# Scores in rows, probabilities turned by DMA transposes, low halves on VectorE: one change to a two-layer cross-attention kernel

## The chip, the cores and the metric

The kernel runs on the 8 cores of one Trainium2 chip. Each core computes two of the 16 batches of the output. Layer 0's attention is computed by every core for all batches (its router chooses tokens over all of them), so no core waits for another. The metric is the device time of the slowest core in microseconds. The kernel before: 813.45 us, the median of 3 runs (813.18 to 899.36).

## The reference, cut to what matters

x is 16 batches of 56 tokens with 128 channels, the context 16 batches of 1500 rows with 128 channels. Four residual steps follow each other:

```
x = x + tanh(g_xattn[0]) * L0_attention(layernorm(x), ctx)     # 16 heads of 64, softmax over 1500 keys
x = x + tanh(g_ffn[0])   * L0_experts(layernorm(x))            # 8 experts, top 224 tokens each, over all batches
x = x + tanh(g_xattn[1]) * L1_attention(layernorm(x), ctx, mask)  # 16 heads of 8
x = x + tanh(g_ffn[1])   * L1_experts(layernorm(x))            # 8 experts, top 2 per token
```

The change is in the first step, whose attention is

```
scores = einsum('bhqd,bhkd->bhqk', q, k) / sqrt(64)
attn   = softmax(scores, axis=-1)
out    = einsum('bhqk,bhkd->bhqd', attn, v)
```

The kernel folds the key weights into the queries and the value weights into the output weights. So each of the 16 heads has queries of 128 channels that meet the raw context, and the probabilities meet the raw context rows too. Per batch that is a matrix of 896 query rows (16 heads by 56 tokens) against 1500 keys.

## The kernel before, in words

**Tiling.** The 896 query rows of a batch are 7 tiles of 128, 112 tiles in all. Batches are cut into units of 4 and 3 tiles (`UNIT_TILES`). Every product is made of bf16 halves: high by high, high by low and low by high (the helper `three`). The queries lie in `qo` (queries_outputs: high and low), the context as `cT_mem` and `cx_mem` (context_T with channels on partitions, context_rows with keys on partitions) with `cT_low` and `cx_low` as the low halves. Both are double buffered by batch. The first output of a unit overwrites its queries in `qo`.

**The loop before** has 384 steps, one for each unit and chunk of 125 keys (`CHUNKS`). A step makes the scores of a chunk transposed, keys on partitions (L546 to L548, three matmuls). VectorE adds minus the row's maximum, spread over partitions (L1398). ScalarE takes the exponential (L1043), and GpSimd makes the low half of the probabilities (L509). TensorE multiplies them with the context rows (L678, L679 with the high probabilities, L682 with the low ones). A column of ones in the context rows gives the sums of the probabilities.

**The maxima before** need a second pass. TensorE makes the scores once more in rows, in bf16 alone (L651). ScalarE copies them to SBUF (L1072), VectorE folds and reduces them (L1371, L1375, L1379), and a matmul with diagonals spreads them (L662). This runs `M_LEAD` = 24 steps ahead.

**The order** on every engine is written out by hand as one loop over `g`, with semaphores between engines. The engines are PE (TensorE), ACT (ScalarE), DVE (VectorE), POOL (GpSimd) and SP, whose queue starts every DMA. Beside the main work the loop holds the second half of the folded queries (`fold_query`), four weight folds, and two of the three token groups' projection, layer norm and router (`group`). The third group, the core's own tokens, is finished after the loop. GpSimd also makes the low halves of the next context in the loop (L491, L501).

**After the loop** come keys and values of layer 1, their mask rows and turned keys moved by DMA (L373 to L383), layer 0's search for its top tokens and experts beside them, then layer 1.

## Time and profile before

| what | value |
|---|---|
| median of 3 runs | 813.45 us |
| the profiled execution's own time | 813.25 us |
| its span, slowest core (core 4) | 811.1 us |
| all cores | 808.0 to 811.1 us, granted TensorE clock 0.964 to 0.968 |
| TensorE busy | 746.4 us, 92% |
| VectorE, ScalarE, GpSimd busy | 77%, 71%, 70% |
| loop's first scores, first work after its end | 56.07 us, 655.20 us |

The span runs from the first to the last instruction. A busy engine is one with an instruction in it. Matmuls overlap in the pipeline, so their durations add up to more than their cost, and the distance between two starts is what one costs. In a timeline the columns are start, duration, engine, line, operation, output<-input with shapes, and in brackets the idle time before it and what ended it. In the table of forms the columns are busy time, mean ns of one, and idle time before. In a table of windows they are busy time of each engine in the stretch (with its instructions), the granted clock, the DMA engines' busy share and the bytes moved in GB/s. SPq rows are the DMA queue's instructions, with the time that issuing took.

### The profile page before, as it was taken

What the parts mean: (1) busy time and instruction counts of PE and PEld (TensorE: products, weight loads), DVE (VectorE), ACT (ScalarE), POOL (GpSimd) and SP (SyncE); (2) the same over time, 40 slices, a digit from 0 to 9 for tenths busy, and PEclk for the clock granted to TensorE, in tenths of its full rate; (3) what the DMA queues carried; (4) which work ended last, traced back from release to release, by engine and by line L of the source; (5) the groups of instructions that cost most, each with busy time, mean ns of one, the idle gap of its engine ahead of it and who ended that gap; (6) DMA issues with size and microseconds to landing.
All of it is one profiled execution on the core that took longest, in us unless ns stands there. A gap on an engine that the chain in (4) does not pass through costs nothing.

```text
span 811.1 us, 18944 instructions; the slowest of 8 cores (808.0 to 811.1 us)
## 1 busy us (share of the span) xinstructions
PE 746.4 (92%) x7155; PEld 578.6 (71%) x7155; DVE 623.5 (77%) x1254; ACT 575.7 (71%) x1248; POOL 564.2 (70%) x698
## 2 busy tenths in 40 slices
PE   5889999999999999999998999999998979459987
PEld 4337777777777777777776777777776858338877
DVE  4689787788898788887679888888767757449943
ACT  2887887788878878887676888887867676425532
POOL 4608896879898898988566979889885741317810
PEclk9999999999999999999999999999999998659988
DMA  7300102020211102072102020110200058770000
GB/s 211 122 7 2 62 17 78 3 77 2 77 38 41 55 25 77 2 207 116 40 2 78 2 77 17 62 47 33 77 2 1 2 80 150 93 186 2 2 2 4
DMA packets 9143, 44.19 MB, mean 54 GB/s; under 512 B 1332, under 2 KB 1444, under 8 KB 8284
## 3 DMA queue, kind: packets, MB, share of 16 engines
q1 hardware_dynamic: 9052, 42.97, 19.3%
q8 instruction: 57, 0.93, 0.5%
q14 instruction: 34, 0.28, 0.1%
HBM read 38.49 MB, written 1.65 MB: 49 GB/s over the span
## 4 chain that ended last, share of the span: by engine, by line
PE 55%; POOL 16%; DVE 10%; ACT 7%; DMA 5%; issue 5%; SPq 3%; DVEq 0%; ACTq 0%
POOL work L509 10%; PE ps L546 7%; PE ps L548 6%; PE ps L547 6%; PE ps L682 6%; PE ps L651 5%; PE ps L678 5%; PE ps L679 5%; POOL context_T_low L491 4%; PE ps L893 3%; DMA queries_outputs<-k_rows 3%; SPq L373 2%; DVE work L1398 2%; POOL context_rows_low L501 2%; ACT work L1043 2%
## 5 line engine op out<-in xcount | busy, mean ns | idle before, releaser
L509 POOL TENSOR_TENSOR work<-work 125x512 bf16<-125x512 f32 (+1 forms) x384 | 365.1, 959 | 129.6 <-ACT work L1043 127.8
L1398 DVE TENSOR_TENSOR work<-ps,work 125x512 f32<-125x512 f32 (+1 forms) x384 | 237.8, 620 | 103.5 <-PE ps L548 96.3
L1043 ACT ACTIVATE work<-work 125x512 f32<-125x512 f32 (+1 forms) x384 | 218.2, 572 | 30.3 <-DVE work L1398 24.1
L678 PE MATMUL ps<-context_rows,work 125*128 125x129 bf16 x1344 | 201.5, 223 | 1.0 <-ACT outputs_scaled L1061 0.9
L679 PE MATMUL ps<-context_rows_low,work 125*128 125x129 bf16 x1344 | 199.0, 219 | 0.0
L679 PEld LDWEIGHTS ps<-context_rows_low,work 125*128 125x128 bf16 x1344 | 131.5, 98 | 33.6
L682 PE MATMUL ps<-context_rows,work 125*128 125x129 bf16 x1344 | 147.2, 221 | 4.8 <-POOL work L509 4.4
L678 PEld LDWEIGHTS ps<-context_rows,work 125*128 125x128 bf16 x1344 | 130.7, 97 | 24.7 <-issue 4.8
L651 PE MATMUL ps<-context_T,queries_outputs 128*128 128x500 bf16 x336 | 130.0, 387 | 9.4 <-ACT scores_for_maxima L1072 5.0
L546 PE MATMUL ps<-queries_outputs,context_T 128*125 128x512 bf16 (+1 forms) x384 | 136.2, 355 | 1.2 <-DVE work L1398 1.0
L548 PE MATMUL ps<-queries_outputs,context_T_low 128*125 128x512 bf16 (+1 forms) x384 | 135.6, 353 | 0.0
L547 PE MATMUL ps<-queries_outputs,context_T 128*125 128x512 bf16 (+1 forms) x384 | 135.3, 352 | 0.0
L1072 ACT ACTIVATE scores_for_maxima<-ps 128x500 bf16<-128x500 f32 x168 | 98.2, 585 | 48.6 <-PE ps L651 48.0
L1072 ACT ACTIVATE x_rows<-ps 128x500 bf16<-128x500 f32 x168 | 98.3, 585 | 48.4 <-PE ps L651 47.3
L682 PEld LDWEIGHTS ps<-context_rows,work 125*128 125x128 bf16 x1344 | 92.1, 96 | 9.8 <-POOL work L509 7.7
L491 POOL TENSOR_TENSOR context_T_low<-context_T 128x250 bf16<-128x250 f32 x90 | 71.7, 797 | 0.0
L547 PEld LDWEIGHTS ps<-queries_outputs,context_T 128*125 128x125 bf16 x384 | 52.9, 138 | 24.0 <-issue 1.3
L541 POOL TENSOR_TENSOR work<-work 125x448 bf16<-125x448 f32 (+1 forms) x46 | 39.0, 873 | 40.2 <-ACT work L1198 40.2
L548 PEld LDWEIGHTS ps<-queries_outputs,context_T_low 128*125 128x125 bf16 x384 | 52.0, 135 | 20.2 <-issue 0.4
L501 POOL TENSOR_TENSOR context_rows_low<-context_rows 125x258 bf16<-125x258 f32 x90 | 63.3, 704 | 0.0
L546 PEld LDWEIGHTS ps<-queries_outputs,context_T 128*125 128x125 bf16 x384 | 53.1, 138 | 7.3 <-DVE work L1398 3.4
L1371 DVE TENSOR_TENSOR x_rows<-x_rows 128x750 bf16<-128x750 bf16 x56 | 52.0, 929 | 1.6 <-ACT x_rows L1072 1.6
(289 smaller groups left out, 1127.6 us busy)
## 6 DMA issues: line engine op xcount, KB each, us to landing
context_rows<-in_ctx_rows SPq DMA_DIRECT2D x16, 755.9 KB
context_T<-in_ctx_T SPq DMA_DIRECT2D x16, 750.0 KB, 4.4
W<-in_W SPq DMA_DIRECT2D x2, 2048.0 KB, 21.1
queries_outputs<-mask_bias_and_ones SPq DMA_DIRECT2D x6, 375.0 KB
queries_outputs<-k_rows SPq DMA_DIRECT2D x6, 375.0 KB
M_N_split<-in_V SPq DMA_DIRECT2D x1, 2048.0 KB, 25.3
work<-in_w_fold SPq DMA_DIRECT2D x1, 1024.0 KB, 7.3
W<-in_w_fold SPq DMA_DIRECT2D x1, 1024.0 KB, 20.7
```

The source lines that it names most:

```text
L491: pool.tensor_tensor(cT_part(b % 2, 1, part), cT_mem[:, b % 2, part], cT_part(b % 2, 0, part), ALU.subtract).then_inc(sem("cT_lo"), 1)
L509: pool.tensor_tensor(prob_l[:, s % 3, 0:R], prob_f[:, s % 3, 0:R], high(prob_f[:, s % 3, 0:R]), ALU.subtract).then_inc(sem("p_lo"), 1)
L546: pe.matmul(dst, w(0), m(0), start=start, stop=False, skip_group_check=True)
L547: pe.matmul(dst, w(0), m(1), start=False, stop=False, skip_group_check=True)
L548: return pe.matmul(dst, w(1), m(0), start=False, stop=stop, skip_group_check=True)
L651: pe.matmul(bank(MX, BANKK), qo[:, 0, col + P * t:col + P * (t + 1)], cT_part(b % 2, 0, slice(BANKK * j, BANKK * (j + 1))), start=True, st ...
L678: pe.matmul(pv_out(u, i, CW), w, high_c, start=c == 0 and i % 2 == 0, stop=False, skip_group_check=True)
L679: pe.matmul(pv_out(u, i, CW), w, low_c, start=False, stop=False, skip_group_check=True)
L682: last = pe.matmul(pv_out(u, i, CW), prob_l[:, s % 3, P * i:P * (i + 1)], high_c, start=False, stop=c == KC - 1, skip_group_check=True)
L1043: act.activation(prob_f[:, s % 3, 0:R], shifted[:, s % 2, 0:R], ACT.Exp).then_inc(sem("exp_f"), 1)
L1072: act.activation(mxs[m // 3 % 2][:, BANKK * j:BANKK * (j + 1)], bank(MX, BANKK), ACT.Copy).then_inc(sem("mx_cp"), 1)
L1398: dve.tensor_tensor(shifted[:, s % 2, 0:R], bank(ST + s % 2, R, KP), minus_max[:, u % 2, 0:R], ALU.add).then_inc(sem("shifted"), 1)
```

## The change

The rows of scores become the only scores. A step of the loop is now one tile of 128 query rows against all 1500 keys:

- TensorE makes the scores in rows with all three products, 9 matmuls of 500 columns into three PSUM banks. Two sets of three banks alternate (`scores_of`).
- VectorE takes the maximum of 1500 PSUM columns in one reduction, with the sign changed, and a small operation after it (`maxima_of`).
- ScalarE takes the exponential from PSUM with the maximum as bias, and accumulates the row's sum (`exponentials`). A second instruction copies it to bf16 (`probabilities_high`).
- GpSimd makes the low half of a tile's probabilities, 1500 columns.
- SP turns both halves by a DMA transpose each, 128 rows by 1536 bf16 (`turned`, a ring of 3). 224 transposes in all.
- TensorE multiplies 12 chunks of 128 keys, with 36 matmuls of 128 columns as before, and without the column of ones.
- The low halves of the next context are made by VectorE, in 3 pieces of 500 and 3 of 512 columns. The context is loaded in those six pieces.
- The second pass for the maxima, the diagonals and their spreading are gone. Scaling the outputs moves from ScalarE to VectorE.
- The weights W2 and a part of W1 of layer 0's experts are loaded at the loop's end, since their space holds turned probabilities in the loop. Before, both were loaded inside it.

Of the scores, the queries' second half is now made inside the loop, and the first scores follow the first 11 heads of the first half.

```
+            for tau in range(TILES):
+
+                sp.wait_ge(sem("p_hi"), tau + 1)
+                if tau >= RING:
+                    sp.wait_ge(sem("pv_mm"), tau - RING + 1)
+                sp.dma_start_transpose(turned[tau % RING][:, 0], prob_rows[tau % 2][0]).then_inc(sem(f"turned_hi{tau % RING}"), 16)
+                sp.wait_ge(sem("p_lo"), tau + 1)
+                sp.dma_start_transpose(turned[tau % RING][:, 1], prob_rows[tau % 2][1]).then_inc(sem(f"turned_lo{tau % RING}"), 16)
+                piece = low_piece(tau, CT_LOAD)
...
+            sp.wait_ge(sem("pv_mm"), TILES - 2)
+            sp.dma_start(W2[:, 0:3], W2_d[:, 0:3]).then_inc(sem("ld_W2a"), 16)
+            sp.wait_ge(sem("pv_mm"), TILES - 1)
+            sp.dma_start(W2[:, 3:6], W2_d[:, 3:6]).then_inc(sem("ld_W2b"), 16)
+            sp.wait_ge(sem("pv_mm"), TILES)
+            sp.dma_start(W1[:, 4:7], W1_d[:, 4:7]).then_inc(sem("ld_W1b"), 16)
+            sp.dma_start(W2[:, 6:E], W2_d[:, 6:E]).then_inc(sem("ld_W2c"), 16)
...
+            for g in range(1 - LEAD, TILES):
+                tau = g + LEAD - 1
+                if tau < TILES:
+
+                    pool.wait_ge(sem("p_hi"), tau + 1)
+                    if tau >= 2:
+                        pool.wait_ge(sem(f"turned_lo{(tau - 2) % RING}"), 16 * ((tau - 2) // RING + 1))
+                    hi, lo = (rows[:, 0:NK] for rows in prob_rows[tau % 2])
+                    pool.tensor_tensor(lo, prob_f[tau % 2], hi, ALU.subtract).then_inc(sem("p_lo"), 1)
...
+            def scores(tau, pieces=range(3)):
+
+                b, t = divmod(tau, BT)
...
+                    if tau >= 2:
+                        pe.wait_ge(sem("exp_f"), tau - 1)
...
+                dst = scores_of(tau)
+                for j in pieces:
+                    if t == 0:
+                        pe.wait_ge(sem("cT_lo"), LOWS * b + j + 1)
+                    last = three(pe, dst[:, j, :], lambda a: qo[:, a, P * tau:P * (tau + 1)],
+                                 lambda a: cT_part(b % 2, a, slice(BANKK * j, BANKK * (j + 1))))
...
+                v = turned[tau % RING]
+                for a, ready in enumerate(("turned_hi", "turned_lo")):
+                    pe.wait_ge(sem(f"{ready}{tau % RING}"), 16 * (tau // RING + 1))
+                    for c in range(KC):
+                        n = LAST_KEYS if c == KC - 1 else P
+                        for low in range(2 - a):
+                            last = pe.matmul(bank(OT, C), v[0:n, a, c, :], cx_part(b % 2, low, slice(C * c, C * (c + 1)))[0:n],
+                                             start=a + c + low == 0, stop=a == 1 and c == KC - 1, skip_group_check=True)
...
+            def exponentials(tau):
+
+                act.wait_ge(sem("minus_max"), tau + 1)
+                if tau >= 2:
+                    act.wait_ge(sem("p_lo"), tau - 1)
+                act.activation(prob_f[tau % 2].rearrange("p (j k) -> p j k", k=BANKK), scores_of(tau), ACT.Exp,
+                               bias=m_neg[:, tau % 4:tau % 4 + 1], accum_out=sums[:, tau % 8:tau % 8 + 1]).then_inc(sem("exp_f"), 1)
...
+            def maxima_of(tau):
+
+                dve.wait_ge(sem("sc_mm"), tau + 1)
+                now = slice(tau % 4, tau % 4 + 1)
+                dve.tensor_reduce(m_raw[:, now], scores_of(tau), mybir.AxisListType.XY, ALU.max, negate=True).then_inc(sem("m_raw"), 1)
+                dve.wait_ge(sem("m_raw"), tau + 1)
+                r = rcol[:, tau:tau + 1]
+                dve.tensor_scalar(m_neg[:, now], m_raw[:, now], r, r, ALU.subtract, ALU.add).then_inc(sem("minus_max"), 1)
...
+            for g in range(-LEAD, TILES + 1):
+                if g >= 1:
+                    scale_outputs(g - 1)
...
+                if g + LEAD < TILES:
+                    maxima_of(g + LEAD)
+                if 0 <= g < TILES:
+                    side(2 * g)
+                piece = low_piece(g, CT_LOW)
+                if piece:
+                    context_T_low(*piece)
+                piece = low_piece(g, CX_LOW)
+                if piece:
+                    context_rows_low(*piece)
```

Three places of the order on the engines follow. The first is SP, whose queue starts every DMA, in the second and third batch. Before, two loads per batch stand alone:

```order
L360 DMA context_T<-in_ctx_T 128x1500 [waits st_mm]
L363 DMA context_rows<-in_ctx_rows 125x1548 [waits pv_mm]
L360 DMA context_T<-in_ctx_T 128x1500 [waits st_mm]
L363 DMA context_rows<-in_ctx_rows 125x1548 [waits pv_mm]
L360 DMA context_T<-in_ctx_T 128x1500 [waits st_mm]
```

Now (W, work and x_rows are the spaces that hold rows and turned probabilities):

```order
L377 DMA_TRANSPOSE W<-x_rows 128x12x128 [waits pv_mm,p_hi]
L379 DMA_TRANSPOSE W<-W 128x12x128 [waits p_lo]
L346 DMA context_T<-in_ctx_T 128x500 [waits sc_mm]
L377 DMA_TRANSPOSE W<-work 128x12x128 [waits pv_mm,p_hi]
L379 DMA_TRANSPOSE W<-work 128x12x128 [waits p_lo]
L346 DMA context_T<-in_ctx_T 128x500 [waits sc_mm]
```

Two transposes per tile stand in the queue, and in six of seven tiles a piece of the next but one context stands behind them.

The second place is VectorE in the middle of a batch. Before, the subtractions of the maximum alternate with the folds of the second pass:

```order
L1398 TENSOR_TENSOR work<-ps,work 125x512 [waits exp_f,st_mm]
L1371 TENSOR_TENSOR scores_for_maxima<-scores_for_maxima 128x750 [waits mx_cp]
L1398 TENSOR_TENSOR work<-ps,work 125x512 [waits exp_f,st_mm]
L1375 TENSOR_TENSOR scores_for_maxima<-scores_for_maxima 128x376 [waits dve_chain]
L1398 TENSOR_TENSOR work<-ps,work 125x512 [waits exp_f,st_mm]
L1379 TENSOR_REDUCE tile_score_maxima<-scores_for_maxima 128x1 [waits dve_chain]
```

Now:

```order
L1401 TENSOR_SCALAR outputs_scaled<-ps,reciprocal_sums 128x128 [waits rden,pv_mm]
L1456 RECIPROCAL reciprocal_sums<-probability_sums 128x1 [waits exp_f]
L1407 TENSOR_REDUCE tile_score_maxima<-ps 128x1 [waits sc_mm]
L1410 TENSOR_SCALAR minus_maxima<-tile_score_maxima,rcol 128x1 [waits m_raw]
L1298 TENSOR_TENSOR context_rows_low<-context_rows 128x512 [waits pv_mm,ld_cx02]
L1401 TENSOR_SCALAR outputs_scaled<-ps,reciprocal_sums 128x128 [waits rden,pv_mm]
```

A piece of a context's low half (L1298 here, L1289 for context_T) stands ahead of the scaling of the next tile's outputs.

The third place is TensorE at a unit's end, with the scores' matmuls and the turning of a finished unit's outputs (L718; L710 is the product with the context rows):

```order
L580 MATMUL ps<-context_T,queries_outputs 128x500 [waits exp_f]
L581 MATMUL ps<-context_T_low,queries_outputs 128x500
L582 MATMUL ps<-context_T,queries_outputs 128x500
L718 MATMUL ps<-ident,outputs_scaled 128x128 [waits pv_out]
L718 MATMUL ps<-ident,outputs_scaled 128x128 x3
...
L710 MATMUL ps<-context_rows,W 128x128 [waits turned_hi1,o_lo,pv_out]
L710 MATMUL ps<-context_rows_low,W 128x128
```

The product of a tile waits for its turned high halves and for the scaling of the tile before (`pv_out`), since both tiles' outputs use one PSUM bank.

## Rows read from the trace of the kernel before

**Rows 1.** The page, busy time of each engine.
```profile
PE 746.4 (92%) x7155; PEld 578.6 (71%) x7155; DVE 623.5 (77%) x1254; ACT 575.7 (71%) x1248; POOL 564.2 (70%) x698
```

**Rows 2.** Windows: the loop, and what follows it.
```profile
60.00:655.00 595.00, 581.85 (x5817) 455.94 (x5818) 486.86 (x915) 461.35 (x993) 487.29 (x564) 1.00 0.13 45
655.00:811.00 156.00, 120.31 (x1134) 100.46 (x1133) 98.25 (x246) 74.53 (x183) 54.17 (x61) 0.83 0.38 67
```

**Rows 3.** Timeline of TensorE in one step of the loop.
```profile
322.54 0.38 PE L651 MATMUL ps<-context_T,queries_outputs 128*128 128x500 bf16 x1
322.76 0.38 PE L546 MATMUL ps<-queries_outputs,context_T 128*125 128x512 bf16 x1
...
323.41 0.23 PE L678 MATMUL ps<-context_rows,work 125*128 125x129 bf16 x1
...
323.88 0.40 PE L682 MATMUL ps<-context_rows,work 125*128 125x129 bf16 x4
324.12 0.39 PE L651 MATMUL ps<-context_T,queries_outputs 128*128 128x500 bf16 x1
```

**Rows 4.** Timeline of TensorE, folded queries before the loop, and the first scores.
```profile
30.71 0.35 PE L546 MATMUL ps<-xn_split,M_N_split 128*128 128x448 bf16 x1
...
56.07 0.63 PE L546 MATMUL ps<-queries_outputs,context_T 128*125 128x512 bf16 x1
```

**Rows 5.** Timeline of TensorE at the loop's end.
```profile
654.85 0.52 PE L691 MATMUL ps<-ident,outputs_scaled 128*128 128x128 f32 x3
655.20 0.38 PE L546 MATMUL ps<-context_T,kv_split 128*128 128x500 bf16 x1
```

**Rows 6.** Groups by line and form: ScalarE, VectorE and GpSimd.
```profile
L1072 ACT ACTIVATE x_rows<-ps 128x500 bf16<-128x500 f32 x168 | 98.3, 585 | 48.4 <-PE ps L651 47.3 <-DVE tile_score_maxima L1379 0.3
...
L1043 ACT ACTIVATE work<-work 125x512 f32<-125x512 f32 x192 | 119.8, 625 | 18.3 <-DVE work L1398 15.3 <-PE ps L682 2.8
...
L1043 ACT ACTIVATE work<-work 125x384 f32<-125x384 f32 x192 | 98.4, 520 | 12.0 <-DVE work L1398 8.8 <-PE ps L682 3.0
...
L1505 DVE TENSOR_REDUCE mx<-ps 112x1 f32<-112x1000 f32 x16 | 19.1, 1195 | 14.3 <-PE ps L871 14.1
...
L1508 DVE TENSOR_REDUCE mx<-ps 112x1 f32<-112x500 f32 x16 | 10.7, 668 | 0.0
```

**Rows 7.** Timeline of VectorE: one fold of the maxima.
```profile
250.31 1.37 DVE L1371 TENSOR_TENSOR scores_for_maxima<-scores_for_maxima 128x750 bf16<-128x750 bf16 x1
```

**Rows 8.** Timeline of GpSimd in the same stretch, and one piece later.
```profile
250.23 1.04 POOL L509 TENSOR_TENSOR work<-work 125x512 bf16<-125x512 f32 x1 [0.53 <-ACT work L1043]
251.23 0.91 POOL L491 TENSOR_TENSOR context_T_low<-context_T 128x250 bf16<-128x250 f32 x1
...
329.18 0.60 POOL L491 TENSOR_TENSOR context_T_low<-context_T 128x250 bf16<-128x250 f32 x1
```

**Rows 9.** Line L1371 alone: shortest, median and longest in ns.
```profile
L1371 DVE TENSOR_TENSOR scores_for_maxima<-scores_for_maxima x56: 528/802/1373, 38.2 to 618.7; 128x750 bf16<-128x750 bf16 x56
```

**Rows 10.** Windows with DMA traffic: start, one context load, mask and key rows.
```profile
0.00:20.00 20.00, 11.40 (x62) 8.97 (x62) 8.80 (x35) 5.82 (x10) 9.52 (x51) 1.00 0.80 212
...
39.00:41.00 2.00, 1.76 (x9) 0.61 (x8) 1.86 (x5) 2.00 (x5) 0.00 (x0) 1.00 0.31 130
...
660.00:680.00 20.00, 15.79 (x98) 13.65 (x98) 14.07 (x45) 13.20 (x38) 5.26 (x5) 0.83 1.00 118
```

**Rows 11.** Timeline of SP's queue: a context load, and mask rows copied inside SBUF.
```profile
127.30 0.33 SPq L360 DMA_DIRECT2D context_T<-in_ctx_T  x1
...
658.38 7.64 SPq L373 DMA_DIRECT2D queries_outputs<-mask_bias_and_ones  x4
...
667.25 9.32 SPq L373 DMA_DIRECT2D queries_outputs<-mask_bias_and_ones  x4
```

**Rows 12.** The chain that ended last, after the loop: its longest DMA pieces.
```profile
679.07 14.33 DMA k_rows<-context_rows_low
...
696.40 21.08 DMA queries_outputs<-k_rows
```

More of the change, by code:

```diff
@@ L687, in transpose_outputs @@
             def transpose_outputs(u):
[L688 to L690 removed]
+                n, tau0 = unit(u)
+                pe.wait_ge(sem("pv_out"), tau0 + n)
+                for i in range(n):
                     last = pe.transpose(bank(OT)[:, P * i:P * (i + 1)], o_n[:, i, :], ident[:, :])
@@ L756, in _, with side @@
+            def side(hs):
+                if hs % 2 and hs // 2 in range(H):
+                    fold_query(H + hs // 2)
+                if hs in FOLD_AT:
+                    k = 4 + FOLD_AT.index(hs)
                     pe.wait_ge(sem("ld_vo"), 16)
@@ new lines, in group, with side @@
+                    act.activation(group_of(sig, i), bank(side_of(i), n), ACT.Exp, scale=-1.0).then_inc(sem("g_ez"), 1)
+            def side(hs):
+                if hs % 2 and hs // 2 in range(H):
+                    query_high(H + hs // 2)
+                if hs in FOLD_AT:
+                    fold(4 + FOLD_AT.index(hs))
+                for i, part, piece in group_parts(hs):
+                    group(i, part)
+            for g in range(1 - LEAD, TILES + 1):
+                ahead = g + LEAD - 1
+                if ahead < TILES:
+                    exponentials(ahead)
+                if g >= 1:
+                    side(2 * g - 1)
+                if g >= 1 and ended_unit(g - 1) is not None:
+                    outputs_high(ended_unit(g - 1))
+                if ahead < TILES:
+                    probabilities_high(ahead)
+                if 0 <= g < TILES:
+                    side(2 * g)
@@ L1425, in _, with outputs_low, side @@
+            def outputs_low(u):
+                n, tau0 = unit(u)
+                dve.wait_ge(sem("o_hi"), u + 1)
+                part = slice(P * tau0, P * (tau0 + n))
+                minus(qo[:, 1, part], bank(OT, P * n), qo[:, 0, part]).then_inc(sem("o_lo"), 1)
+            def side(hs):
+                if hs == MASK_AT:
                     dve.wait_ge(sem("ld_mask"), 16)
                     dve.tensor_scalar(mbias, mask_i, 0.0, MASKED, ALU.is_equal, ALU.mult).then_inc(sem("mbias"), 1)
-                if g == MASK_STEP + 6:
+                if hs % 2 and hs // 2 in range(H):
+                    dve.wait_ge(sem("mbias"), 1)
+                    query_low(H + hs // 2)
+                if hs in FOLD_AT:
+                    fold(4 + FOLD_AT.index(hs))
+                if hs == BIAS_AT[0]:
+                    dve.wait_ge(sem("ob_mm"), 1)
+                    dve.tensor_copy(ob_r[:, :], bank(LOOP_SIDE, C, 1)).then_inc(sem("ob_r"), 1)
+                if hs == BIAS_AT[1]:
+                    dve.wait_ge(sem("ob_T"), 1)
+                    dve.tensor_tensor(ob[:, :], bank(LOOP_SIDE, 1), small[:, BO:BO + 1], ALU.add).then_inc(sem("ob"), 1)
+                if hs == KEEP_AT:
```

571 lines of the change are left out of this document (240 added, 331 removed).

## The prediction, made before the changed kernel was run

> **What bounds the kernel now.** I read the page's busy times first. TensorE is busy 92% of the span, the others 70 to 77% [rows 1]. The table of windows then separates the loop from what follows it. Between 60 and 655 us TensorE is busy 581.9 of 595 us, at the full granted clock, while the DMA engines are busy 13% of the time [rows 2]. So the loop is TensorE's own work, and time leaves it only when matmuls leave. The timeline of TensorE gives their cost: from start to start, a scores matmul of 512 columns takes 0.217 us ((323.41 - 322.76) / 3), one of 500 columns 0.22 us, and a product of 129 columns 0.059 us ((323.88 - 323.41) / 8) [rows 3]. The first scores start at 56.07 us [rows 4] and the loop ends at 655.20 us [rows 5]. The last 156 us are another matter: the chain there runs through DMA pieces of 14.3 and 21.1 us [rows 12], with the DMA engines busy all the time in its first 20 us [rows 10].
>
> **TensorE's work after the change.** Per tile of 128 rows there are 9 scores matmuls and 36 products: 9 x 0.217 + 36 x 0.059 = 4.08 us, for 112 tiles 457 us. Before, a batch had 24 x 3 chunk matmuls, 21 for the maxima and 252 products. The 21 are gone, 4.6 us per batch (21 x 0.22) and 74 us in 16 batches. The scores and products themselves stay as many columns as they were. Still to be paid: turning the outputs, 0.117 us a tile (0.35 / 3) [rows 5], 13 us. The folded queries that follow the first scores: 21 heads of three matmuls of 448 columns, 0.57 us each, 12 us. Before, the 16 of the second half stood ahead of the loop. The projection of the two token groups in the loop is 16 heads x 3 x (0.19 + 0.147), the column cost of rows 3 scaled to 448 and 336 columns, 16 us. Folds, biases and layer-norm matmuls are some 5 us. The sum is 457 + 13 + 12 + 16 + 5 = 503 us.
>
> **The start.** Eleven heads now precede the first scores. The eleventh starts at 30.71 us [rows 4], so TensorE begins the loop's work at 31.3 us. Ahead of the first product stand, one after the other, the first scores, a maximum, an exponential, a copy, a low half and two transposes. TensorE has five tiles of scores and six heads for that time (13 us). At the end the same chain follows the last scores, against four products (8.5 us). I take 8 us of idle for both ends.
>
> **The other engines per tile.** ScalarE's 384 and 512 columns take 520 and 625 ns, 0.82 ns a column, and 500 columns from PSUM 585 ns [rows 6]. So 1500 columns are about 1.41 us, and the exponential and the copy together 2.8 us. VectorE's reductions of 500 and 1000 PSUM columns take 668 and 1195 ns [rows 6], 1.05 ns a column, so 1500 take 1.72 us. With the small operations (0.2 to 0.4 us each) and the pieces of context, it comes to 3 us. GpSimd takes 1.04 us for 512 columns and 0.60 us for 250 [rows 8], 1.68 ns a column, so a low half of 1500 is 2.70 us. All are under TensorE's 4.5 us (503 / 112). Two sets of three banks: scores 1.95, maximum 1.72, exponential 1.41 and some 0.6 us of hand-overs are 5.7 us per two tiles, again less than 9.
>
> **VectorE against GpSimd.** Here I see the main loss. The fold of maxima at L1371 takes 0.53 us at its shortest and 1.37 us at its longest [rows 9]. The long one started at 250.31 us [rows 7], when GpSimd had begun a 1.04 us low half at 250.23 [rows 8]. GpSimd's next piece then took 0.91 us instead of 0.60. The two engines thus exclude each other in such operations (two inputs in SBUF), each for the other's whole instruction. L1398, which reads PSUM, never shows this. GpSimd's instruction is now 2.70 us long and runs 60% of the time, and VectorE issues 90 context pieces (six per batch for 15 batches) with both inputs in SBUF. Behind each stands the scaling of a tile's outputs, and behind that TensorE's next product. A piece comes about when a product ends: 0.8 to 2 us of waiting, 0.6 us of its own, 0.4 us of scaling, 1.8 to 3.0 us in all. The next scores cover 1.95 us. So each piece costs TensorE 0 to 1.05 us. I take 0.55, the middle: 90 x 0.55 = 50 us. The ends are 0 and 95 us.
>
> **The transposes, the unknown.** No row of the trace has one. Each moves 128 x 1536 bf16, 0.393 MB. The fastest DMA traffic is a context load, 130 GB/s at a busy share of 0.31, so 419 GB/s or 0.94 us. The long loads at the start give 212 / 0.80 = 265 GB/s, 1.48 us. The slowest is the stretch of mask rows, 118 GB/s at a share of 1.00 [rows 10], 3.33 us. Copies inside SBUF exist in one place: two groups of 1.34 MB took SP's queue 7.64 and 9.32 us [rows 11], 159 GB/s, 2.48 us per 0.393 MB. I take 1.48 us, since transposes and loads both touch all 128 partitions and the mask copies only 16. With 0.22 MB of context per tile (0.84 us) that is 3.8 us per tile, hidden under 4.9 (TensorE's 4.5 and the losses). The ring of three tiles leaves a transpose some 9 us from its buffer's release to its use, so landing time is hidden as well. The ends, 0.94 and 3.33 us, are kept for the range.
>
> **After the loop.** The rest of the expert weights (1.31 MB) is now loaded behind the last product, ahead of the mask rows in the same queue: 5 us at 265 GB/s, of which 3 us pass anyway before the mask rows are issued (655.20 to 658.38) [rows 5, 11]. I add 3 us to the 156.
>
> **The sum.** 31 + 503 + 8 + 50, and the 13 us that TensorE idles in the loop today (595 - 582) [rows 2], which I keep for the layer norms inside it: the loop ends at 605 us instead of 655. With 159 us behind it the span is 764 us. The profiled execution took 813.25 us for a span of 811.1, and the median is 813.45, so 2 us are added: **766 us**, 6% faster.
>
> **Rivals.**
>
> *The transposes become the bound* (the other side). If a transpose takes what the copies inside SBUF took, 2.48 us, DMA needs 2 x 2.48 + 0.84 = 5.8 us per tile. Then the time is 45 (the first product) + 112 x 5.8 + 7 + 159 + 2 = 863 us. It decides from 2.25 us per transpose on: (811 - 211) / 112 = 5.36 us per tile, less 0.84, halved. For it: the copies inside SBUF are the nearest kind of traffic, their issue kept SP busy for about 2 us each where a plain load took 0.33 [rows 11], and SP issues every transpose in order. Against it: those copies write to 16 partitions, and traffic over 128 ran up to 419 GB/s. 
>
> *GpSimd and VectorE do not meet.* If the pieces fall between GpSimd's instructions, the 50 us go: 716 us. For it: before, the median fold lost only 0.27 us (802 against 528 ns) [rows 9]. Against it: the instruction it meets is 2.6 times as long. Chance 0.13.
>
> *The maximum's small operation waits for GpSimd too.* It reads SBUF, and all of ScalarE's and TensorE's next work hangs on it. In mid-batch the banks leave slack. At the 31 unit ends two tiles of scores follow each other, and TensorE waits up to 1.9 us more: 31 x 1.9 = 59, 825 us. For it: the chain is in order on three engines. Against it: it has one tensor input, not two. Chance 0.11.
>
> **Numbers.** The forecast has 0.48, for 725 to 800 us (transposes of 0.94 to 2.0 us, pieces of 0.15 to 0.9 us). What a measurement of this kernel can tell from no change is about 2%, 797 to 830 us. Faster by over 2%: 0.47 of the forecast, 0.13 of the second rival, 0.01 of the first, 0.61. Within 2%: 0.01 + 0.03 of the first + 0.07 of the third, 0.11. Slower: 0.24 + 0.04, 0.28. The range is 710 to 870 us: it leaves out 0.04 below and 0.14 above, the transposes between 2.5 and 3.33 us.
>
> **What would show it.** In the changed profile: the pitch of scores and products (0.217 and 0.059 us), and TensorE's busy time in the loop near 500 us. The time to landing of a transpose, and the DMA share: 0.8 in the loop by the forecast, near 1.0 or a busy SP queue by the first rival. TensorE's idle time ahead of products: behind VectorE's scaling by the forecast, behind a transpose by the first rival. Context pieces of up to 3 us on VectorE against 0.6 us if the engines do not meet. The small operation behind the maximum at 0.15 us, or up to 2.7 us. The forecast is wrong if a transpose takes over 2.2 us, or if TensorE's granted clock falls in the loop because of its waits.

## The result, and the profile after

The changed kernel takes **819.43 us** (median of 4 executions, 819.1 to 821.73), against 813.42 for the kernel before on the same chip. The ratio is 1.0081, with a 95% interval of 1.0058 to 1.0104. It is 0.8% slower, which is within the 2% that the forecast counted as no change, where 6% faster was forecast. Where a median and a ratio of a kernel below do not match, slow executions, most of them with one die at a lower granted clock, count in the median and not in the ratio. Its profiled execution has a span of 820.0 us on the slowest core; the other cores have 801.8 to 816.2 us.

The page of the changed kernel: span, busy times, and from the table of 40 slices the granted clock, the DMA share and the DMA traffic.

```profile
span 820.0 us, 16433 instructions; the slowest of 8 cores (801.8 to 820.0 us)
...
PE 684.4 (83%) x6643; PEld 484.1 (59%) x6643; DVE 616.4 (75%) x944; ACT 464.3 (57%) x608; POOL 416.4 (51%) x244
...
PEclk9998999999999899999999999998999898759998
DMA  7397999989999789979989989999787989760000
```

TensorE lost 62 us of work against [rows 1], yet the span grew, so some 70 us of waiting are new. The DMA engines, at 13% in the loop before [rows 2], are now at 0.94 in the loop. By the page of the profile alone the transposes look like the new bound. That reading is wrong, as the second experiment shows.

The start and the end of the loop on TensorE (start, duration, engine, line):

```profile
30.27 0.38 PE L580 MATMUL ps<-context_T,queries_outputs 128*128 128x500 bf16 x1
...
663.22 0.52 PE L718 MATMUL ps<-ident,outputs_scaled 128*128 128x128 f32 x3 [0.53 <-DVE outputs_scaled L1401]
663.57 0.38 PE L580 MATMUL ps<-context_T,kv_split 128*128 128x500 bf16 x1
```

The loop runs from 30.3 to 663.6 us. Before, it ended at 655.20 [rows 5], and 605 was forecast. What follows it takes 156.4 us, as before. So the loop is 59 us longer than forecast (663.6 for 605), and the rest of the span does not add to the miss. The window over the loop (busy time of each engine, then granted clock, DMA share and GB/s):

```profile
30.30:664.00 633.70, 543.23 (x5403) 369.44 (x5402) 503.39 (x651) 377.23 (x405) 341.38 (x112) 0.96 0.94 183
```

TensorE is busy 543 of 634 us and idle for 90. The groups on VectorE, GpSimd and TensorE say behind what (busy us, mean ns of one, then idle time before it and its releaser):

```profile
L1407 DVE TENSOR_REDUCE tile_score_maxima<-ps 128x1 f32<-128x1500 f32 x112 | 191.4, 1709 | 43.6 <-PE ps L582 43.4
L1298 DVE TENSOR_TENSOR context_rows_low<-context_rows 128x512 bf16<-128x512 f32 x45 | 94.8, 2107 | 0.0
L1289 DVE TENSOR_TENSOR context_T_low<-context_T 128x500 bf16<-128x500 f32 x45 | 88.8, 1973 | 0.0
...
L1410 DVE TENSOR_SCALAR minus_maxima<-tile_score_maxima,rcol 128x1 f32<-128x1 f32 x112 | 30.6, 273 | 4.1
```

```profile
L551 POOL TENSOR_TENSOR work<-work 128x1500 bf16<-128x1500 f32 x56 | 171.5, 3063 | 151.4 <-ACT work L1090 139.6 <-DMA W<-work 11.8
```

```profile
L710 PE MATMUL ps<-context_rows,W 128*128 128x128 bf16 x2464 | 243.4, 220 | 33.5 <-DVE outputs_scaled L1401 31.8 <-issue 1.5
...
L718 PE MATMUL ps<-ident,outputs_scaled 128*128 128x128 f32 x112 | 21.5, 314 | 48.7 <-DVE outputs_scaled L1401 48.7
```

The same context pieces by line: shortest, median and longest in ns.

```profile
L1289 DVE TENSOR_TENSOR context_T_low<-context_T x45: 616/2236/3421, 47.8 to 597.3; 128x500 bf16<-128x500 f32 x45
```

```profile
L1298 DVE TENSOR_TENSOR context_rows_low<-context_rows x45: 678/2355/3427, 67.2 to 622.7; 128x512 bf16<-128x512 f32 x45
```

The 90 pieces take 184 us on VectorE. At their shortest they would take 45 x 0.616 + 45 x 0.678 = 58 us. So 125 us, 1.4 us for each, is waiting inside the instruction. TensorE waits 80.5 us (31.8 + 48.7) for the scaling of outputs at L1401.

One such place, from the timeline of the changed kernel:

```profile
300.51 3.03 POOL L551 TENSOR_TENSOR work<-work 128x1500 bf16<-128x1500 f32 x1 [1.29 <-ACT work L1090]
...
300.97 3.11 DVE L1298 TENSOR_TENSOR context_rows_low<-context_rows 128x512 bf16<-128x512 f32 x1
...
301.31 0.38 PE L582 MATMUL ps<-context_T,queries_outputs 128*128 128x500 bf16 x1
...
304.01 0.34 DVE L1401 TENSOR_SCALAR outputs_scaled<-ps,reciprocal_sums 128x128 f32<-128x128 f32 x1
...
304.40 0.94 PE L718 MATMUL ps<-ident,outputs_scaled 128*128 128x128 f32 x4 [2.71 <-DVE outputs_scaled L1401]
...
305.13 0.62 PE L580 MATMUL ps<-context_T,queries_outputs 128*128 128x500 bf16 x1
...
305.55 0.62 PE L581 MATMUL ps<-context_T_low,queries_outputs 128*128 128x500 bf16 x1
...
308.05 0.38 PE L581 MATMUL ps<-context_T_low,queries_outputs 128*128 128x500 bf16 x1
308.26 0.38 PE L582 MATMUL ps<-context_T,queries_outputs 128*128 128x500 bf16 x1
```

GpSimd starts its low half at 300.51 and holds until 303.54. The piece starts on VectorE at 300.97 and ends at 304.08, about 0.54 us behind GpSimd's end, nearly a piece's own length. The scaling stands behind it, and behind the scaling TensorE idles for 2.71 us. This is the end of a unit, where TensorE has only three matmuls of scores (0.65 us, from 300.88 us on) to do between the product of the last tile and the turning of the outputs, which needs that scaling. In the middle of a unit it has nine. Of the 80.5 us of waits for the scaling, 48.7 stand at 28 unit ends, 1.74 us each. Over the whole loop 82 of the 90 pieces start while GpSimd's instruction runs, 1.37 us after its start on average. The Trainium skill has the waiting of the two engines as a rule ("SBUF — State Buffer", on the shared port pair): a VectorE instruction with two inputs in SBUF and a GpSimd instruction that reads SBUF exclude each other, whoever starts first, for the whole instruction. The trace agrees with that rule (3.11 us instead of 0.68).

The wait costs twice. The windows of these stretches (granted clock is the third number from the end):

```profile
301.70:304.40 2.70, 0.00 (x0) 0.00 (x0) 2.70 (x3) 0.99 (x2) 1.84 (x1) 1.00 1.23 164
304.40:308.00 3.60, 3.60 (x11) 1.70 (x12) 0.83 (x3) 1.94 (x2) 0.61 (x1) 0.53 1.02 175
308.00:312.00 4.00, 4.00 (x45) 2.80 (x43) 2.93 (x3) 2.03 (x3) 2.43 (x1) 0.99 1.13 235
```

After 2.7 us without a matmul the granted clock is 0.53, about the lower level of 1.2 GHz, for 3.6 us. The scores' pitch there is 0.42 us (305.55 - 305.13) instead of 0.21 (308.26 - 308.05). Then it is back at 2.4 GHz.

### The profile page after: what moved, and what is told of

The parts are those of the page before. It is cut to its first block, busy times and chain, and to the rows that moved or that the text cites. A ratio compares the mean times of both kernels' runs of the same rounds, so it can differ in the third digit from the quotient of the medians.

```text
span 820.0 us, 16433 instructions; the slowest of 8 cores (801.8 to 820.0 us)
## 1 busy us (share of the span) xinstructions
PE 684.4 (83%) x6643; PEld 484.1 (59%) x6643; DVE 616.4 (75%) x944; ACT 464.3 (57%) x608; POOL 416.4 (51%) x244
## 3 DMA queue, kind: packets, MB, share of 16 engines
HBM read 38.69 MB, written 1.65 MB: 49 GB/s over the span
## 4 chain that ended last, share of the span: by engine, by line
PE 47%; DVE 37%; DMA 6%; issue 4%; SPq 3%; ACT 2%; POOL 1%; DVEq 0%; ACTq 0%; POOLq 0%
DVE tile_score_maxima L1407 12%; PE ps L710 11%; DVE context_rows_low L1298 9%; PE ps L580 7%; DVE context_T_low L1289 7%; PE ps L582 7%; PE ps L581 7%; PE ps L930 3%; PE ps L718 3%; DMA queries_outputs<-k_rows 3%; DVE outputs_scaled L1401 2%; DMA k_rows<-context_rows_low 2%; PE ps L970 2%; PE ps L908 2%; SPq L415 2%
## 5 line engine op out<-in xcount | busy, mean ns | idle before, releaser
L710 PE MATMUL ps<-context_rows,W 128*128 128x128 bf16 (+1 forms) x2688 | 251.5, 221 | 33.5 <-DVE outputs_scaled L1401 31.8
L1080 ACT ACTIVATE work<-ps,minus_maxima 128x1500 f32<-128x1500 f32 x112 | 169.3, 1512 | 169.6 <-DVE minus_maxima L1410 168.6
L551 POOL TENSOR_TENSOR work<-work 128x1500 bf16<-128x1500 f32 x56 | 171.5, 3063 | 151.4 <-ACT work L1090 139.6
L710 PEld LDWEIGHTS ps<-context_rows,W 128*128 128x128 bf16 (+1 forms) x2688 | 210.5, 96 | 57.4 <-DVE outputs_scaled L1401 49.2
L551 POOL TENSOR_TENSOR W<-work,x_rows 128x1500 bf16<-128x1500 f32 x56 | 170.0, 3036 | 130.9 <-ACT x_rows L1090 108.4
L1407 DVE TENSOR_REDUCE tile_score_maxima<-ps 128x1 f32<-128x1500 f32 x112 | 191.4, 1709 | 43.6 <-PE ps L582 43.4
L710 PE MATMUL ps<-context_rows_low,W 128*128 128x128 bf16 x1344 | 166.7, 219 | 0.0
L580 PE MATMUL ps<-context_T,queries_outputs 128*128 128x500 bf16 x336 | 136.6, 406 | 4.8 <-ACT work L1080 3.8
L582 PE MATMUL ps<-context_T,queries_outputs 128*128 128x500 bf16 x336 | 135.7, 404 | 0.0
L710 PEld LDWEIGHTS ps<-context_rows_low,W 128*128 128x128 bf16 x1344 | 131.2, 98 | 7.0 <-issue 0.4
L581 PE MATMUL ps<-context_T_low,queries_outputs 128*128 128x500 bf16 x336 | 133.1, 396 | 0.0
L1298 DVE TENSOR_TENSOR context_rows_low<-context_rows 128x512 bf16<-128x512 f32 x45 | 94.8, 2107 | 0.0
L1289 DVE TENSOR_TENSOR context_T_low<-context_T 128x500 bf16<-128x500 f32 x45 | 88.8, 1973 | 0.0
L718 PE MATMUL ps<-ident,outputs_scaled 128*128 128x128 f32 x112 | 21.5, 314 | 48.7 <-DVE outputs_scaled L1401 48.7
L1401 DVE TENSOR_SCALAR outputs_scaled<-ps,reciprocal_sums 128x128 f32<-128x128 f32 x112 | 38.0, 339 | 31.2 <-PE ps L710 31.2
```

Source lines behind the costliest of these rows:

```text
L551: pool.tensor_tensor(lo, prob_f[tau % 2], hi, ALU.subtract).then_inc(sem("p_lo"), 1)
L580: pe.matmul(dst, w(0), m(0), start=start, stop=False, skip_group_check=True)
L581: pe.matmul(dst, w(0), m(1), start=False, stop=False, skip_group_check=True)
L582: return pe.matmul(dst, w(1), m(0), start=False, stop=stop, skip_group_check=True)
L710: last = pe.matmul(bank(OT, C), v[0:n, a, c, :], cx_part(b % 2, low, slice(C * c, C * (c + 1)))[0:n], start=a + c + low == 0, stop=a == 1 ...
L718: last = pe.transpose(bank(OT)[:, P * i:P * (i + 1)], o_n[:, i, :], ident[:, :])
```

## The experiments

Two theories stood at first. **Theory P**: VectorE's context pieces wait for GpSimd's 3.03 us instruction, and what stands behind them holds TensorE. **Theory D**: the transposes fill the DMA engines, and the loop goes at their pace. All ratios are against the kernel before, run beside on the same chip, with a 95% interval.

### Taking the pieces away

```diff
                 part = ...
+                if b == 1:
                     dve.tensor_tensor(cT_part(b % 2, 1, part), ...).then_inc(sem("cT_lo"), 1)
+                else:
+                    dve.sem_inc(sem("cT_lo"), 1)
```
and the same for the context rows.

> The 84 context pieces on VectorE from the third batch on are left out (the low halves of the context stay those of the first two batches), everything else stands. Theory P (VectorE's pieces wait for GpSimd's 3.03 us instruction, and the scaling behind them makes TensorE wait): the pieces took 184 us on VectorE and 81 us of TensorE's idle time stood behind the scaling; most of that goes, 740 to 765 us. Theory D (the DMA engines, at a busy share of 0.93 to 0.99 in the loop, bound it): above 800 us, with TensorE now waiting for turned halves.

Measured: 772.06 us, ratio 0.9487 (0.9435 to 0.9539). 47 us go with the pieces. That is far from Theory D's time, and 7 us above the range of Theory P, so something else holds this kernel as well. TensorE's waits for the scaling fall from 80.5 to 25.7 us. New waits appear on ScalarE, for transposes that have not yet freed the rows:

```profile
L1090 ACT ACTIVATE work<-work 128x1500 bf16<-128x1500 f32 x56 | 81.4, 1453 | 61.7 <-DMA W<-work 61.5
L1090 ACT ACTIVATE x_rows<-work 128x1500 bf16<-128x1500 f32 x56 | 81.4, 1453 | 49.0 <-DMA W<-x_rows 48.7
```

In the changed kernel these waits were 14 us. So the pieces had hidden something of the transposes.

### Taking half of the transposes away

```diff
-                sp.wait_ge(sem("p_lo"), tau + 1)
-                sp.dma_start_transpose(turned[tau % RING][:, 1], prob_rows[tau % 2][1])...
...
-    last = pe.matmul(bank(OT, C), v[0:n, a, c, :], ...
+    last = pe.matmul(bank(OT, C), v[0:n, 0, c, :], ...
```

> The 112 transposes of the low halves are left out, and the products of the low halves read the turned high ones (as many matmuls, and they still wait for GpSimd's low half). Theory P: 805 to 820 us, since nothing on VectorE or GpSimd changes. Theory D: the DMA work per tile falls from about 5.2 to 3 us and with it the time, to 740 to 770 us.

Measured: 819.11 us, ratio 1.0075 (1.005 to 1.0101), the changed kernel's time. It is inside Theory P's range. The window from 200 to 400 us, in the changed kernel and in this one:

```profile
200.00:400.00 200.00, 172.61 (x1735) 116.80 (x1736) 158.57 (x192) 116.84 (x122) 112.79 (x37) 0.95 0.97 188
...
200.00:400.00 200.00, 172.89 (x1792) 118.82 (x1790) 167.15 (x197) 120.68 (x126) 115.47 (x39) 0.98 0.62 119
```

The DMA share fell from 0.97 to 0.62 and the time did not move. Theory D falls for the kernel as changed. A share near 1 was no bound.

### Undoing one part, and splitting GpSimd's instruction

The third part of the change undone: the pieces are GpSimd's again.

```diff
 (GpSimd, behind its low half)
+                piece = low_piece(g, CT_LOW)
+                if piece:
+                    context_T_low(*piece)
 ... and the same for the rows; both taken out of VectorE's loop
```

> The third part of the change alone is undone: the 90 context pieces are made by GpSimd, behind its low half of the same step, and VectorE has none. Theory P: VectorE no longer waits for GpSimd; GpSimd has 3.03 + 0.8 x 1.1 = 3.9 us per tile, under the 5.4 of a tile: 745 to 780 us. Theory D: above 800 us.

Measured: 776.04 us, ratio 0.9498 (0.9435 to 0.9562). This is inside Theory P's range. The other two parts of the change are worth 5% then. The one small part, giving 90 instructions to VectorE instead of the less busy GpSimd, turned this into a loss.

GpSimd's low half in three instructions of 500 columns instead of one:

```diff
-    pool.tensor_tensor(lo, prob_f[tau % 2], hi, ALU.subtract).then_inc(sem("p_lo"), 1)
+    for k in range(3):
+        part = slice(NK // 3 * k, NK // 3 * (k + 1))
+        last = pool.tensor_tensor(lo[:, part], prob_f[tau % 2][:, part], hi[:, part], ALU.subtract)
+    last.then_inc(sem("p_lo"), 1)
```

> GpSimd makes the low half of a tile in three instructions of 500 columns instead of one of 1500, so that VectorE can come between. Theory P: a context piece waits for about 1 us at most, its mean falls from 2.04 to 1.1 to 1.3 us, TensorE's idle time behind the scaling falls by half or more: 765 to 795 us. Theory D: 815 to 825 us.

Measured: median 776.17 us, ratio 0.9397 (0.9358 to 0.9437), which is 765 us, the lower end of Theory P's range. Everything is still done, by the same engines, so it is the waiting of the pieces that costs, and not VectorE's own work on them. The pieces, by line:

```profile
L1292 DVE TENSOR_TENSOR context_T_low<-context_T x45: 664/1071/1646, 46.7 to 549.1; 128x500 bf16<-128x500 f32 x45
```

```profile
L1301 DVE TENSOR_TENSOR context_rows_low<-context_rows x45: 675/1144/1635, 67.2 to 574.8; 128x512 bf16<-128x512 f32 x45
```

The longest wait follows GpSimd's instruction: 3.43 us against 3.03 us of one instruction, 1.65 us against 1.13. Six instructions of 250 columns:

> GpSimd's low half in six instructions of 250 columns (0.6 us each by the row of 250 columns before) instead of one of 1500. Theory P (a context piece waits for the rest of one instruction of GpSimd): pieces of at most 1.2 us, mean under 0.9, but the time stays within 765 to 780 us, as with three instructions, if something else has become the bound, and comes to 745 to 765 us if the pieces still are. GpSimd's own fixed cost per instruction (about 0.05 to 0.2 us) makes its work 3.6 us per tile at most, under 5 us.

Measured: median 762.25 us, ratio 0.9329 (0.9267 to 0.9392), 760 us; in the profiled execution all cores have 744.3 to 751.5 us. The pieces and TensorE's window over the loop, which ends at 591 us here:

```profile
L1292 DVE TENSOR_TENSOR context_T_low<-context_T x45: 617/674/1174, 47.5 to 533.8; 128x500 bf16<-128x500 f32 x45
```

```profile
30.30:591.20 560.90, 517.07 (x5401) 361.10 (x5399) 385.86 (x651) 374.32 (x403) 452.49 (x672) 1.00 1.07 205
```

The time is in the range that was expected if the pieces still held the kernel. Now the median piece hardly waits (674 ns against 617 at the shortest). Against the changed kernel the loop is 72.8 us shorter (633.7 - 560.9). TensorE idles 47 us less, and its matmuls are busy for 26 us less (543.2 - 517.1), at a granted clock of 1.00 instead of 0.96. Of the scores and products, 160 start at some double pitch behind the one before in the changed kernel and 21 here, which makes 20 of the 26 us. So over a quarter of the difference between these two executions is the lower clock behind the waits, and not the waits. Three lengths of GpSimd's instruction (1500, 500 and 250 columns; mean piece 2.04, 1.08 and 0.81 us; 819, 765 and 760 us) order the time as Theory P asks, though the intervals of three and of six instructions overlap. This is the fastest complete kernel of the study, together with the one that also moves the pieces (below), 7% under the kernel before.

### Where a piece stands in VectorE's order

The pieces of the changed kernel, still against GpSimd's whole instruction, go right behind a tile's scaling instead of right ahead of the next one.

```diff
                     dve.reciprocal(rden[:, now], sums[:, now]).then_inc(sem("rden"), 1)
+                piece = low_piece(g, CT_LOW)
+                if piece:
+                    context_T_low(*piece)
 ... and the same for the rows; both taken out below side(2 * g)
```

> The kernel as changed, with VectorE's context pieces issued right behind the scaling of a tile's outputs instead of right ahead of the next one; they now stand ahead of the maximum of a tile. GpSimd's low half stays one instruction of 1500 columns, so the pieces wait as long as before. It asks whether the wait hurts by what stands behind it. Theory P (TensorE loses the time because the scaling, and its own turning of the outputs, stand behind the piece): TensorE's waits for the scaling go from 80 us to under 30 us; the maximum is now late instead, which two sets of banks cover in part: 770 to 800 us. Rival Q (VectorE's 125 us of waiting cost the same wherever they stand): 812 to 825 us, the waits move to the scores, behind ScalarE's exponential and the maximum.

Measured: 771.5 us, ratio 0.9484 (0.947 to 0.9498). On VectorE and TensorE:

```profile
L1289 DVE TENSOR_TENSOR context_T_low<-context_T 128x500 bf16<-128x500 f32 x45 | 73.8, 1641 | 0.0
L1298 DVE TENSOR_TENSOR context_rows_low<-context_rows 128x512 bf16<-128x512 f32 x45 | 66.7, 1482 | 0.0
```

```profile
L710 PE MATMUL ps<-context_rows,W 128*128 128x128 bf16 x2464 | 242.9, 220 | 22.5 <-DVE outputs_scaled L1401 20.3 <-issue 1.5 <-DVE queries_outputs L1259 0.6
...
L718 PE MATMUL ps<-ident,outputs_scaled 128*128 128x128 f32 x112 | 19.0, 287 | 19.6 <-DVE outputs_scaled L1401 19.5
```

Moving a few instructions by a few places gives 48 us. TensorE's wait for the scaling halves (80.5 to 39.8 us), where under 30 was expected. The experiment is not a clean one. I had assumed that the pieces would wait as long as before, but their waiting fell too, from 125 to 82 us (140.5 - 58), since at the new place they meet GpSimd less often: 62 of 90 start while its instruction runs, against 82. So position and number of meetings both changed, and their shares are not told apart. Rival Q, by which the time would not move, is refuted.

With six instructions as well:

> Six instructions of 250 columns for GpSimd's low half, and the context pieces behind the scaling instead of ahead of it. The pieces were still 0.79 to 0.83 us in split_six, with 13.5 us of waits of the products for the scaling. If this is all that is left to be had there: 755 to 765 us, at most 8 us under split_six (762.25). If the maximum behind the piece becomes late: 762 to 775 us.

Measured: 761.88 us, ratio 0.9338 (0.9296 to 0.9379), the same as six instructions alone. Both expectations allow this time. Once GpSimd's instruction is short, the place no longer changes the time by anything that can be measured.

Moving the scaling itself back to ScalarE, with three instructions on GpSimd:

```diff
 (ScalarE, ahead of exponentials(ahead))
+                if g >= 1:
+                    scale_outputs(g - 1)
+    act.activation(o_n[:, t, :], bank(OT, C), ACT.Copy, scale=rden[...]).then_inc(sem("pv_out"), 1)
```

> GpSimd's low half in three instructions of 500 columns, and in addition the scaling of a tile's outputs is done by ScalarE (0.37 us each before) instead of VectorE, so that no context piece stands ahead of it. Theory P2 (what is left of VectorE's waits still holds TensorE: 60 us behind the scaling in split_low_half): 745 to 765 us, TensorE's waits for the scaling under 25 us. Theory D2 (the DMA engines set the pace by now): 765 to 780 us, the waits move from the scaling to the transposes. Against both: ScalarE gets 40 us more work in a loop in which it waits for the transposes in order, so the scaling could stand behind such a wait: 780 to 800 us.

Measured: 769.16 us, ratio 0.9415 (0.935 to 0.9481), no different from three instructions alone (0.9397). TensorE's waits for the scaling stay (14.3 + 25.5 = 39.8 us, where under 25 was expected), now behind ScalarE, which waits for transposes in the same queue (69 us). The expectation of Theory P2 failed. The time is in the range of Theory D2.

### What the transposes cost

The transposes by themselves: behind the changed kernel's stored output, six transposes back to back, then six plain copies of the same 0.393 MB inside SBUF.

```diff
             sp.wait_ge(sem("stored"), 16)
+            for k in range(6):
+                sp.dma_start_transpose(turned[k // 2][:, k % 2], prob_rows[0][0]).then_inc(sem("bench"), 16)
+            sp.wait_ge(sem("bench"), 96)
+            for k in range(6):
+                sp.dma_start(turned[k // 2][:, k % 2]..., prob_rows[0][0]).then_inc(sem("bench"), 16)
```

> The kernel as changed; after its output is stored, SP issues six transposes of 128 x 1536 bf16 inside SBUF back to back, waits for all, and then issues six plain copies of the same size (0.393 MB) inside SBUF. It prices a transpose by itself. If a transpose costs the DMA engines 1.48 us as forecast, the six take about 9 to 11 us with the landing of the last; if the pace of the loop (3.3 us to landing, issues 1.3 to 1.9 us apart) is the engines' limit, 13 to 17 us; by 2.5 us each 15 to 18 us. The six plain copies: 6 to 10 us if they run at 265 to 419 GB/s. The whole is 20 to 40 us longer than the kernel as changed.

SP's queue, and windows of both stretches (DMA share and GB/s last):

```profile
816.78 9.96 SPq L434 DMA_TRANSPOSE W<-work  x6
828.97 4.36 SPq L437 DMA_DIRECT2D W<-work  x6
```

```profile
818.00:820.00 2.00, 0.00 (x0) 0.00 (x0) 0.00 (x0) 0.00 (x0) 0.00 (x0) 0.50 1.08 245
820.00:822.00 2.00, 0.00 (x0) 0.00 (x0) 0.00 (x0) 0.00 (x0) 0.00 (x0) 0.50 1.12 235
822.00:824.00 2.00, 0.00 (x0) 0.00 (x0) 0.00 (x0) 0.00 (x0) 0.00 (x0) 0.50 1.14 215
...
832.00:834.00 2.00, 0.00 (x0) 0.00 (x0) 0.00 (x0) 0.00 (x0) 0.00 (x0) 0.50 1.03 413
```

A transpose goes at some 232 GB/s, the mean of these three windows, 1.7 us each. The six with the landing of the last take 12.2 us (816.78 to 828.97), between the ranges that were expected for 1.48 us each and for the pace of the loop. A plain copy over all partitions goes at 413 GB/s, 0.95 us. The forecast's 1.48 us was 13% short, the estimate of 2.6 us from the Trainium skill's figure ("DMA: Bandwidth & Descriptors") was 50% long, and here the measurement decides. The same windows explain the page of the profile: while transposes run back to back the share reads 1.08 to 1.14, and a share above 1 can only mean that packets of one engine overlap in this count. In the loop with its context loads, (2 x 1.7 + 0.84) = 4.2 us a tile stand against a pace of 5.7 us (633 / 112) in the changed kernel and 5.0 (561 / 112) with six instructions.

Whether that is near enough to a bound to matter is a question for the removals. Without the low transposes, on top of three instructions, then of no pieces, then of six instructions:

> GpSimd's low half in three instructions of 500 columns, as before in split_low_half, and in addition the 112 transposes of the low half are left out (the products of the low part read the turned high half). It asks what bounds the kernel once the context pieces are cheap. Theory D2 (the DMA engines are the next bound, at a busy share of 1.03 to 1.16 in the loop of split_low_half): taking half of the transposes away frees the loop, 720 to 745 us, and ScalarE's waits behind a transpose's buffer go from 86 us to under 15. Theory E2 (the engines' own chain is the bound, TensorE 86% busy): 762 to 778 us, as split_low_half, with the DMA share near 0.6. Between the two: both hold TensorE in turn.

> The kernel as changed without 84 of VectorE's 90 context pieces and without the 112 transposes of the low half (the products of the low part read the turned high half). Each alone gave 772.06 us and 819.11 us. If the DMA engines are what holds the kernel at 772 once the pieces are gone (their share 1.10 to 1.18 there): 740 to 755 us, near the 754.7 us of three instructions without low transposes. If not: 765 to 772 us.

> Six instructions of 250 columns for GpSimd's low half, without the 112 transposes of the low half (the products of the low part read the turned high half). Beside split_six (762.25 us, 753 to 770 in the slowest core, cores 744 to 751 us in the profiled execution) it shows what the second transpose still costs: 745 to 752 us if only TensorE's work and a fixed rest are left, 755 to 765 us if the transposes cost nothing by now.

| kernel | with all transposes | without the low ones |
|---|---|---|
| as changed | 819.43 (ratio 1.0081) | 819.11 (1.0075) |
| three instructions | 776.17 (0.9397) | 754.7 (0.9269) |
| six instructions | 762.25 (0.9329) | 748.0 (0.9196) |
| no pieces | 772.06 (0.9487) | 742.1 (0.9118) |

By the ratios, the low transposes cost nothing, 10, 11 and 30 us. So they are hidden in the changed kernel, and come to light as VectorE's waits go. With three instructions the time lies between the two theories' ranges; with no pieces (740 to 755 us) and with six instructions (745 to 752) the expectation held that the transposes cost something. Why they cost 30 us where the pieces are gone and 11 where they are only short stays open. With all transposes, the kernel without pieces is even slower than the one with six instructions (0.9487 against 0.9329), although it does less. ScalarE's waits for the rows' buffers go from 110 us to 6 without pieces. The transposes also spread the cores: 744 to 751 us with six instructions, but 746 to 761 in its twin with the pieces behind the scaling, against 741 to 746 without the low ones. A program of eight cores is as slow as the slowest.

## Why the prediction was wrong

**What held.** TensorE's matmuls got fewer as computed, with the pitch of the scores at 0.22 us where the granted clock was full. GpSimd and VectorE exclude each other. The transposes as such do not set the pace of the changed kernel. TensorE's first scores came at 30.3 us (31.3 forecast). The part behind the loop took 156 us (159): the weight loads ahead of the mask rows cost none of the 3 us added. The small operation behind the maximum never waited: it took 271 to 277 ns in all 112 tiles, so the third rival is out. VectorE's maximum took 1.71 us (1.72), the copy on ScalarE 1.45 (1.41). The engines did meet, so the second rival is out.

**The step that failed is the term of VectorE against GpSimd: "The next scores cover 1.95 us. So each piece costs TensorE 0 to 1.05 us. I take 0.55, the middle: 90 x 0.55 = 50 us."** The term is best measured on the two kernels without low transposes, with and without 84 of the pieces. Between their times it is 77 us (819.1 - 742.1), 0.92 us a piece, near the upper end that I had given. TensorE's waits for the scaling ahead of the products (here L709) and at the unit ends (L717), with the pieces and then without:

```profile
L709 PE MATMUL ps<-context_rows,W 128*128 128x128 bf16 x2464 | 244.0, 221 | 36.7 <-DVE outputs_scaled L1400 35.2 <-issue 1.5
...
L717 PE MATMUL ps<-ident,outputs_scaled 128*128 128x128 f32 x112 | 20.9, 307 | 45.4 <-DVE outputs_scaled L1400 45.4
```

```profile
L709 PE MATMUL ps<-context_rows,W 128*128 128x128 bf16 x2464 | 244.2, 221 | 21.2 <-DVE outputs_scaled L1406 19.7 <-issue 1.5
...
L717 PE MATMUL ps<-ident,outputs_scaled 128*128 128x128 f32 x112 | 18.7, 285 | 5.9 <-DVE outputs_scaled L1406 5.9
```

The loop is 71 us shorter without the pieces (623.1 and 552.0 us in the profiled executions). TensorE idles 55 us less in it and is busy 16 us less.

- **The cover was wrong.** A piece with its wait and the scaling took 2.38 us on average in the changed kernel (2.04 + 0.34), just the middle of the 1.8 to 3.0 us that I had added up. But nine matmuls of scores, 1.95 us, stand ahead of what needs the scaling only in the middle of a unit. At the 31 unit ends inside the loop there are three, 0.65 us, and the outputs' turning stands between them and the other six. 39.5 of the 55 us are waits at unit ends (45.4 - 5.9), 15.5 stand ahead of the products. That the waits add up to nearly my 50 us is luck: a piece at a unit end costs about three times the 0.55 us, and any other about half of it.
- **The clock had no price.** I had named it among what could go wrong. Scores and products at double pitch make 7 of the 16 us of busy time here, and 20 us between the changed kernel and the one with six instructions. The other 9 us I did not split.
- **GpSimd's low half** takes 3.03 us, not 2.70: from 512 columns on I had added 1.68 ns a column, where 1500 columns take 2.02 each. The longest waits grew with it.

**The rest of the sum was short, too.** Without pieces and low transposes the loop still runs from 29.4 to 581.4 us, 552 us, where the forecast without its port term gives 524 (503 + 8 + 13). TensorE is busy for 517 us of it, against 503, and idles for 35, against the 21 (8 + 13) that I had taken. 26 of the 35 us are waits for the scaling. Which part of my 503 is short I did not look for.

**Together:** the rest adds 28 us. The port term adds 21 us (71 for 50), or 31 with the changed kernel's own loop (633 - 552 = 81), and the part behind the loop takes 3 us off: 812 to 822 from 766, with 819.43 measured.

**The term of the transposes** was right at nothing for this kernel, but by luck. I had them "hidden under 4.9 (TensorE's 4.5 and the losses)". The changed kernel took 5.7 us a tile. At 5.0 us a tile, with six instructions and close to the pace that I had forecast, the low halves' transposes cost 11 us. The sum that I gave for the Trainium skill's figure, "about 820 to 880 us", is off as well: by the first rival's own formula 2.6 us gives 890.

**The first rival** (transposes as the bound, 863 us) fell with the second experiment. Its condition, 2.25 us per transpose, was not met: 1.7 us. The range of 710 to 870 us held the result.

## What to carry to other kernels

Before work with two inputs in SBUF is moved from GpSimd to VectorE, look at how long the longest instruction on GpSimd is, at what stands behind the moved one, and at how much work the waiting engine has in between, at each place of the order and not on average. The price here was up to that length for one piece, and TensorE's clock afterwards; the busy shares of the engines did not show it. Splitting the long instruction or putting the short one elsewhere in the order got back all of it, as compared with leaving the pieces on GpSimd. A DMA share near 1 is not yet a bound, and a transfer that is hidden behind losses may come to light when they go.

## What the runs showed of the hardware

- GpSimd's subtraction of f32 with a bf16 result took 0.66 us for 250 columns, 1.14 for 500, and 3.03 for 1500. Three of 500 take 3.4 us, little more than one of 1500.
- TensorE's granted clock was at about half (0.53) for 3.6 us after one idle stretch of 2.7 us, and the scores' pitch there was 0.42 instead of 0.21 us.
- A piece of a context's low half on VectorE (two inputs in SBUF) took 0.62 us alone and up to 3.43 us against GpSimd's 3.03 us instruction. GpSimd's instruction, 3.03 us at the median, took 3.58 us at most.
- A transpose of 128 x 1536 bf16 inside SBUF took 1.7 us of all DMA engines, 1.8 times a plain copy. In the loop it took 4.2 us from issue to landing (3.3 to 6.0), and held SP's queue for 1.5 to 1.9 us at issue (medians), up to 3.4.
- The exponential with a sum has a read of the accumulator behind it on ScalarE, 0.195 us each, 22 us in 112 tiles.
